# Another merge order for the three threads of a software-pipelined conv-attention-FFN kernel

### Which function is being tuned?

```python
x = x + conv0(_gn(x))          # group norm, 2x2 mean and max pooling, squeeze-excite over heads,
x = x + conv1(_gn(x))          # upsampled sigmoid gate
t = _to_tokens(x)              # (128, 36, 512)
t = t + L2_attn(_ln_t(t))      # 16 heads of 32, masked: only later positions are kept
t = t + L2_ffn(_ln_t(t))       # row-quantised input x ternary weight
t = t + L3_attn(_ln_t(t))      # 32 query heads, 8 key/value groups, with biases
t = t + L3_ffn(_ln_t(t))       # 512 -> 2048, rounded to steps of 0.1, gelu, -> 512
```

### What was edited?

Only the order strings differ. In the first merge all engines keep a common string, a new one. In the loop each of the four computing engines has its own string, where all shared one before; the two bodies without C use the same strings with the letter C dropped. Every string has as many letters of each thread as before.

```diff
             'CCCCCCWCCCCCCCCWCCCCCCWCCCCCCCCWCCCCCWCCCCCCCC')
         FIRST = {
             'pe': (
-                'ACAWWCCAWWCCAWCACCCWCAWCCCAWCCAACWCACCWCCCACACWAWCAWWAWCCCWC'
-                'CAWCACWACCACACCACCACDADCDDADDDDDDADDADDADDDDDDADDADDDDDDADAD'
-                'AAAADDADDADDADDDDADAAA'),
+                'WWACAWCCAWCCAWCACCCWCAWCCCAWCCAAWCCACCWCCCACACWAWCAWWACWCCCW'
+                'CACWACAWCACACCACDCADCDDCACADDDDDDADDADDADDDDDDADDADDDDDDADAD'
+                'AAAADDADDDDADDADDADAAA'),
...
         LOOP = {
             'pe': (
-                'BBBABBBABBAABABABBABABABABABABBABBABABBABABABABABABABABABABB'
-                'BBACABCACBCACBCAAACCCCBCCACBABCCBCBCBBABCCCCBCCCABCCCCBACCCA'
-                'CBACBBCBACCBCCBCBCABCAB'),
+                'BBBBABBBABABABABABABABABABABABBABBABABBAABABABABABABBABBACAB'
+                'BBBACABACBACBCACAACCCCBCACCABBCCBBCBCBABCCCCBCACCBCCCCABCCCA'
+                'ACBCBBCBACCBCCBCBCBACBA'),
             'act': (
-                'BBBABBBABBAABABABBABABABABABABBABBABABBABABABABABABABABABABB'
-                'BBACABCACBCACBCAAACCCCBCCACBABCCBCBCBBABCCCCBCCCABCCCCBACCCA'
-                'CBACBBCBACCBCCBCBCABCAB'),
+                'BBBBABBBABABABABABABABABABABABBABBABABBAABABABABABABBABBCAAB'
+                'BBBACABCABACCBCAAACCCCBCCACBABCCBBCBBCABCCCCBCCACBCCCCBACCCC'
+                'AABCBBCBCACBCCBCBCBACBA'),
             'dve': (
-                'BBBABBBABBAABABABBABABABABABABBABBABABBABABABABABABABABABABB'
-                'BBACABCACBCACBCAAACCCCBCCACBABCCBCBCBBABCCCCBCCCABCCCCBACCCA'
-                'CBACBBCBACCBCCBCBCABCAB'),
+                'BBBBABBBABABABABABABABABABABABBABBABABBAABABABABABABBBABCAAB'
+                'BBBBCAACABACBCCAAACCCCBCCACBABCCBBCBBCABCCCCBCCACBCCCCBACCCC'
+                'AABCBBCBCACBCCBCBCBACBA'),
             'pool': (
-                'BBBABBBABBAABABABBABABABABABABBABBABABBABABABABABABABABABABB'
-                'BBACABCACBCACBCAAACCCCBCCACBABCCBCBCBBABCCCCBCCCABCCCCBACCCA'
-                'CBACBBCBACCBCCBCBCABCAB'),
+                'BBBBABBBABABABABABABABABABABABBABBABABBAABABABABABABBABBCAAB'
+                'BBBACABCABACCBCAAACCCCBCCACBABCCBBCBBCABCCCCBCCACBCCCCBACCCC'
+                'AABCBBCBCACBCCBCBCBACBA'),
         }
```

More of the change, by code:

```diff
@@ L374, in build @@
             'pe': (
-                'ACAWWCCAWWCCAWCACCCWCAWCCCAWCCAACWCACCWCCCACACWAWCAWWAWCCCWC'
-                'CAWCACWACCACACCACCACDADCDDADDDDDDADDADDADDDDDDADDADDDDDDADAD'
-                'AAAADDADDADDADDDDADAAA'),
+                'WWACAWCCAWCCAWCACCCWCAWCCCAWCCAAWCCACCWCCCACACWAWCAWWACWCCCW'
+                'CACWACAWCACACCACDCADCDDCACADDDDDDADDADDADDDDDDADDADDDDDDADAD'
+                'AAAADDADDDDADDADDADAAA'),
             'act': (
-                'ACAWWCCAWWCCAWCACCCWCAWCCCAWCCAACWCACCWCCCACACWAWCAWWAWCCCWC'
-                'CAWCACWACCACACCACCACDADCDDADDDDDDADDADDADDDDDDADDADDDDDDADAD'
-                'AAAADDADDADDADDDDADAAA'),
+                'WACAWWCCAWCCAWCACCCWCAWCCCAWCCAAWCCACCWCCCACACWAWCAWWACWCCCW'
+                'CACWACAWCACACCACDCADCDDCACADDDDDDADDADDADDDDDDADDADDDDDDADAD'
+                'AAAADDADDDDADDADDADAAA'),
             'dve': (
-                'ACAWWCCAWWCCAWCACCCWCAWCCCAWCCAACWCACCWCCCACACWAWCAWWAWCCCWC'
-                'CAWCACWACCACACCACCACDADCDDADDDDDDADDADDADDDDDDADDADDDDDDADAD'
-                'AAAADDADDADDADDDDADAAA'),
+                'WACAWWCCAWCCAWCACCCWCAWCCCAWCCAAWCCACCWCCCACACWAWCAWWACWCCCW'
+                'CACWACAWCACACCACDCADCDDCACADDDDDDADDADDADDDDDDADDADDDDDDADAD'
+                'AAAADDADDDDADDADDADAAA'),
             'pool': (
-                'ACAWWCCAWWCCAWCACCCWCAWCCCAWCCAACWCACCWCCCACACWAWCAWWAWCCCWC'
-                'CAWCACWACCACACCACCACDADCDDADDDDDDADDADDADDDDDDADDADDDDDDADAD'
-                'AAAADDADDADDADDDDADAAA'),
+                'WACAWWCCAWCCAWCACCCWCAWCCCAWCCAAWCCACCWCCCACACWAWCAWWACWCCCW'
+                'CACWACAWCACACCACDCADCDDCACADDDDDDADDADDADDDDDDADDADDDDDDADAD'
+                'AAAADDADDDDADDADDADAAA'),
             'sp': (
-                'ACAWWCCAWWCCAWCACCCWCAWCCCAWCCAACWCACCWCCCACACWAWCAWWAWCCCWC'
-                'CAWCACWACCACACCACCACDADCDDADDDDDDADDADDADDDDDDADDADDDDDDADAD'
-                'AAAADDADDADDADDDDADAAA'),
+                'WACAWWCCAWCCAWCACCCWCAWCCCAWCCAAWCCACCWCCCACACWAWCAWWACWCCCW'
+                'CACWACAWCACACCACDCADCDDCACADDDDDDADDADDADDDDDDADDADDDDDDADAD'
+                'AAAADDADDDDADDADDADAAA'),
         }
```

### Where does the old version spend its time?

One profiled execution on the slowest core, in us unless ns is written; L12 is line 12 of the kernel. 1 busy time (PEld: TensorE's weight loads), 2 busy tenths in 40 slices (PEclk: granted clock), 3 DMA queues, 4 the chain that ended last, 5 costly groups with the idle time before them and its releaser, 6 DMA issues.

```text
span 2638.6 us, 50844 instructions
## 1 busy us (share of the span) xinstructions
PE 2288.9 (87%) x20004; PEld 1757.3 (67%) x20004; DVE 1829.9 (69%) x4599; ACT 1439.6 (55%) x3347; POOL 683.2 (26%) x931
## 2 busy tenths in 40 slices
PE   1556989898998989899898989989898998999988
PEld 1335776776777677677767767776776777676756
DVE  4765677768666776866677686668768666766654
ACT  3644655556465555645555565655556555554634
POOL 0111323223232322313232232323223222323212
PEclk9777999998999999899999989999998999999989
DMA  4310000000000000000000000000000000000000
GB/s 156 120 35 10 19 19 10 11 19 19 19 19 19 10 10 19 19 19 19 19 10 10 19 19 19 19 19 10 10 19 19 19 19 19 10 1 10 1 10 10
DMA packets 83102, 57.27 MB, mean 22 GB/s; under 512 B 67888, under 2 KB 67888, under 8 KB 80944
## 3 DMA queue, kind: packets, MB, share of 16 engines
q1 hardware_dynamic: 82864, 54.02, 7.3%
HBM read 35.14 MB, written 18.87 MB: 20 GB/s over the span
## 4 chain that ended last, share of the span: by engine, by line
PE 58%; DVE 23%; ACT 6%; issue 3%; POOL 2%; DVEq 0%; ACTq 0%; POOLq 0%
PE banks L497 37%; PE banks L546 4%; DVE ln_stats_a L1187 3%; PE banks L592 3%; PE banks L577 2%; PE banks L588 2%; PE banks L540 2%; PE banks L561 2%; DVE after_attention_a L1269 2%; PE banks L567 2%; PE banks L508 2%; ACT after_attention_a L1143 1%; ACT work_a L967 1%; DVE after_attention_a L1468 1%; PE banks L645 1%
## 5 line engine op out<-in xcount | busy, mean ns | idle before, releaser
L497 PE MATMUL banks<-region_b,hi_w 128*128 128x288 f16 x2048 | 381.5, 287 | 0.0
L893 POOL TENSOR_TENSOR region_b<-qT_b,region_b 128x288 f16<-128x288 f32 x256 | 224.8, 882 | 527.5 <-ACT region_b L1110 527.4
L497 PE MATMUL banks<-xT_hi_b,hi_w 128*128 128x288 f16 x1024 | 310.5, 303 | 1.0 <-DVE xT_lo_b L1216 1.0
L497 PE MATMUL banks<-xT_lo_b,hi_w 128*128 128x288 f16 x1024 | 310.4, 303 | 0.0
L497 PE MATMUL banks<-xT_hi_b,lo_w 128*128 128x288 f16 x1024 | 309.5, 302 | 0.0
L497 PE MATMUL banks<-region_b,lo_w 128*128 128x288 f16 x1024 | 293.6, 287 | 0.0
L497 PEld LDWEIGHTS banks<-region_b,hi_w 128*128 128x128 f16 x2048 | 201.3, 98 | 50.4
L1260 DVE TENSOR_REDUCE row_max_b<-banks 72x16 f32<-72x576 f32 x128 | 95.7, 747 | 163.1 <-PE banks L546 162.9
L1091 ACT ACTIVATE h_steps<-banks,descale 128x288 int16<-128x288 f32 x256 | 127.4, 498 | 147.7 <-PE banks L497 147.3
L831 POOL TENSOR_TENSOR work_a<-kvT_a,block 128x576 f32<-128x576 f32 x128 | 154.3, 1211 | 72.8 <-ACT kvT_a L1042 44.9
L588 PE MATMUL banks<-ident,after_attention_a 128*72 128x128 f32 x512 | 94.9, 317 | 88.0 <-DVE after_attention_a L1277 87.5
(11 more groups left out here) (294 smaller groups left out, 6590.3 us busy)
## 6 DMA issues: line engine op xcount, KB each, us to landing
kvT_a<-conv_out SPq DMA_DIRECT2D x64, 144.0 KB, 3.4
out_tokens<-region_b SPq DMA_DIRECT2D x16, 576.0 KB, 3.7
after_attention_a<-in_x SPq DMA_DIRECT2D x13, 576.0 KB, 3.8
conv_out<-after_attention_a SPq DMA_DIRECT2D x13, 576.0 KB, 2.9
region_b<-in_w SPq DMA_DIRECT2D x6, 1024.0 KB, 4.6
region_b<-in_q SPq DMA_DIRECT2D x2, 1024.0 KB, 5.4
lo_w<-in_o SPq DMA_DIRECT2D x2, 1024.0 KB, 9.5
lo_w<-in_w SPq DMA_DIRECT2D x2, 1024.0 KB, 4.5
```

The costliest lines, as they stand in the source:

```text
L497: r = mm(dst, wp[:, c, cols], xp[:, c, :], start=(c == 0 and k == 0), stop=(c == chunks - 1 and k == 2))
L893: pool.tensor_tensor(al[:, g, :], hs[:, g % FB, :], ah[:, g, :], ALU.subtract).then_inc(al_ok.sem, 1)
```

### How long did it take before?

| | before |
|---|---|
| median of 3 runs | 2640.29 us (2638.88 to 2641.17) |
| the profiled execution: its time, its span | 2640.34 us, 2638.6 us |
| TensorE (PE) busy | 2288.9 us, 87% |
| VectorE (DVE) busy | 1829.9 us, 69% |
| ScalarE (ACT) busy | 1439.6 us, 55% |
| GpSimd (POOL) busy | 683.2 us, 26% |
| convolution input load (576 KB), median from issue to landing | 3.8 us |
| share of the chain that ended last | PE 58%, DVE 23%, ACT 6%, issue 3%, POOL 2% |

### What did the forecast say?

TensorE, busy 140.4 of each 153.6 us loop body, left only 13.2 us idle to change. Thirteen bodies times 2.22 us gave 28.9 us at most, trimmed to 26 us: 2614 us, range 2580 to 2648.

### What happened to the run time?

Run time stayed within half a per cent, down by 0.21%.

| | before | after |
|---|---|---|
| median | 2639.95 us (14 runs, 2638.32 to 2641.31) | 2634.34 us (14 runs, 2632.26 to 2636.67) |
| ratio, 95% interval | | 0.9979 [0.9971, 0.9988] |
| span of the profiled execution | 2638.6 us | 2633.0 us |
| TensorE busy, VectorE busy | 2288.9, 1829.9 us | 2300.7, 1857.2 us |
| mean granted clock of TensorE (1 is full speed) | 0.935 | 0.926 |

The kernel became 5.6 us faster, 0.21%, where 26 us were forecast. The first view is SyncE's queue of the kernel before: the store of a convolution's result, in the first two rows from the first merge, in the others once in each loop body (start in us, duration of the issue).

What follows compares the result with a forecast made beforehand.

Steps and rivals of the forecast that it cites:

- The convolution's first sum moves out of VectorE's saturated stretch: Loop, VectorE: a 2.22 us reduction moves into idle time, so the mixing matmul's 6.8 us wait shrinks by as much.
- Two attention steps now follow each other without the layer norm's transposes between them: TensorE, fifteen bodies: about 1.6 us of cover becomes waiting, mix no earlier, 2664 us; slower by over 0.2% had chance 0.24.
- the lost cover on TensorE: TensorE in the attention: transposes of about 1.6 us no longer fill the time between two steps, in a VectorE-limited stretch.
- All work stays, so only TensorE's idle time can change: Loop body of 153.6 us: the order only permutes steps, so only TensorE's 13.2 us of idle time can change.
- The wait for attention probabilities stays at 5.7 us: Loop body, TensorE waiting for VectorE: 5.7 us should stay, since only a small VectorE shift moves ahead of it.
- The two weight steps ahead in the first merge: First merge: two weight steps put ahead, effect not sized, counted as nothing.
- A body is a sum of work and waits: Loop: 2.22 us off one wait shortens each of thirteen bodies as much, 28.9 us at most.

### Why was the prediction wrong in size?

The measured outcome is 5.6 us of gain, from the first merge alone. In the loop a gain is eaten by a loss: the earlier sum of the convolution's input on VectorE is worth 20.4 us alone, and six attention steps that each stand one step earlier among the layer norm's and the hidden blocks' steps cost 22.6 us when added to it and 32.6 us inside the new strings. That the kernel became faster at all is luck: the gain came from the first merge, which the prediction counted as nothing, and the loop, where it looked for 26 us, gave none.

- *The convolution's first sum moves out of VectorE's saturated stretch, and the mixing matmul comes earlier by its 2.22 us.* Right in mechanism, too large in size, 28.9 us counted and 20.4 us measured: with that one letter moved and nothing else, the kernel took 2620.46 us instead of 2640.82 us, 1.6 us for each body where 2.22 us were counted. The step took VectorE for the only holder of the mix. Once the sum is early, VectorE idles 0.93 us ahead of the first attention's residual until TensorE's transposes for it are done, so TensorE's arrival there is the next limit. The mix itself comes 0.7 and 1.1 us earlier by turns (65.2 and 64.8 us after the first scores of the attention, against 65.9 us).
- *Two attention steps now follow each other without the layer norm's transposes between them, which at worst costs 1.6 us a body; this stayed out of the sum.* This is the step that failed: the loss was left out of the sum, and it took all that the loop had to gain. The edit puts each of six steps of the first attention one step of the grouped attention's thread earlier, and it delays TensorE's arrival at the end of the attention by 1.75 us in the body shown (38.68 us after the first scores of the attention against 36.93 us with the edit undone) and by 1.5 us on average. Added alone to the kernel with the moved sum it cost 22.6 us (2643.03 us); undone in the new kernel it took it from 2634.34 to 2601.71 us.
- *Why it costs was seen too narrowly.* The prediction counted only the lost cover on TensorE. The edit also moves the other engines. A mask product on GpSimd now runs beside VectorE's product of the probabilities, which takes 1.40 us instead of 0.45 us, and TensorE waits 2.44 us for it instead of 1.49 us. GpSimd computes the inverse root of the layer norm in the grouped attention's thread behind one more attention step, 2.3 us later against the first scores, and ScalarE normalises 3.8 us later, after which TensorE's transposes wait 0.53 us. TensorE's clock stays at half speed for 10.2 us instead of 6.8 us: of the 1.75 us, 1.21 us are the same 337 matmuls taking longer (32.32 us against 31.11 us, at a mean granted clock of 0.87 against 0.91), and 0.54 us are idle time. This chain is read from the traces; no run moved the letters of one engine alone.
- *All work stays, so only TensorE's idle time can change.* Not so: with the same 20004 matmuls TensorE was busy 2300.7 us instead of 2288.9 us, and VectorE 1857.2 us instead of 1829.9 us with the same 4599 instructions. The order of the steps also set TensorE's mean granted clock (0.926 instead of 0.935) and, in the attention steps shown, how long VectorE's products take beside GpSimd's.
- *The wait for attention probabilities stays at 5.7 us, as nothing large moves ahead of it.* The total is right, 5.7 us in both kernels, but by luck: its two parts changed from 1.49 and 4.24 us to 2.44 and 3.25 us, since the mask products on GpSimd moved and slow other instructions of VectorE.
- *The two weight steps ahead in the first merge were counted as nothing.* The first merge gave the 5.6 us: with its old string put back the kernel took 2640.62 us, as before. With its new string the load of the grouped attention's key weights starts at 72.16 us instead of 78.75 us. That it is the two weight steps at the start, and not another moved letter, is not shown.
- *A body is a sum of work and waits, so a gain of 2.2 us in one wait shortens it by 2.2 us.* Only roughly. With 12 more matmuls in each body (1.47 us at the high clock) bodies settled at 153.60 us, unchanged; with 12 fewer the kernel became 33.7 us faster where the sum says 23.5 us. So gains and losses in this loop do not add to better than about 1.5 us a body. The mean length of a settled body was 153.60 us in four kernels of different work or order (before, after, with 12 more matmuls, and with the interleave added to the moved sum) and 151.32 us in two (with 12 fewer, and with the interleave undone in the new kernel). So 153.60 us in the new kernel need not mean that its gain and its loss are equal amounts. Why these lengths are shared stays open.

Undone in the new kernel, the interleave leaves 2601.71 us, some 13 us less than the moved sum and the first merge add up to (2640.8 - 20.4 - 5.6 = 2614.8 us). About 7 us of that lie in the loop (bodies of 151.32 us against 151.89 us with the moved sum alone) and 4.6 us behind the last store of the convolution. Which of the remaining letters gives that, or whether it is only that gains do not add here, was not tried.

### What carries over to other kernels?

Where several threads are merged into one order per engine, walk each moved letter through every engine, not only through the one that waits: here an edit of the order, which added no work, brought GpSimd's small inverse root 2.28 us later, ahead of ScalarE's normalising and TensorE's transposes, and made a product of VectorE take 1.40 us instead of 0.45 us. Sum all parts of such a change, with the likely loss at its own price and not as an either-or rival, and look for the second-last arrival at the place where a wait is to shrink. Before trusting a sum of one or two us in a loop body, test whether the body follows such a change at all, by adding and taking away a known piece of work.

### What did the runs show of the hardware beyond what was expected?

TensorE's granted clock falls around the waits and comes back some us after work resumes: in the body of the kernel after it is 0.50 for 10.2 us, from 901.4 to 911.6 us, around a wait of 3.25 us that ends at 905.76 us, and TensorE is busy 6.95 us of them. 0.50 is the lower of the clock's two levels, 1.2 GHz. The Trainium skill, "TensorE: Matmul & The Clock Gate", section "Part 1: The HAM clock gate", names two states of the clock, 1.2 and 2.4 GHz; the stretches at 0.50 and 1.00 here agree. Bodies of different work settled at one length, 153.60 us, and others took two, three or four lengths by turns (151.5 and 152.3 us with the sum moved alone).

The same VectorE operation takes very different times beside GpSimd. In the kernel after with the interleave taken out, these are VectorE's centring in the attention steps of two successive samples (A16 and A17), over 128 x 288 elements, and GpSimd's masks beside the first:

```profile
895.05 2.84 DVE L1269 TENSOR_TENSOR after_attention_a<-after_attention_a,row_max_a 128x288 f32<-128x288 f32 x1
...
899.79 0.46 DVE L1269 TENSOR_TENSOR after_attention_a<-after_attention_a,row_max_a 128x288 f32<-128x288 f32 x1
...
894.70 1.15 POOL L831 TENSOR_TENSOR work_a<-kvT_a,block 128x576 f32<-128x576 f32 x1
895.80 0.66 POOL L831 TENSOR_TENSOR work_a<-kvT_a,pair 128x288 f32<-128x288 f32 x1
896.43 1.14 POOL L831 TENSOR_TENSOR work_a<-kvT_a,block 128x576 f32<-128x576 f32 x1
```

It takes 0.46 us in A17, with GpSimd idle, and 2.84 us in A16, where three GpSimd products run from 894.70 to 897.57 us: it ends 0.3 us behind the last of them. So it is in every settled body before, too (2.82 to 2.84 us); in the kernel after no centring in the loop takes over 1.3 us, but the product behind it takes 2.21 us. The Trainium skill, "SBUF — State Buffer", section "SBUF: two separate sides", says that a VectorE operation with two SBUF inputs and a GpSimd operation that reads SBUF exclude each other for a whole instruction; this trace agrees. So the order of steps on GpSimd also sets VectorE's durations.
